# Distance attention: the row maxima of four of a tile's 32 heads subtracted on ScalarE

## The chip, the cores and the metric

The kernel runs on one core of a Trainium2 chip. The metric is the time of one execution on the device in microseconds (us). Five engines of the core have instruction streams of their own and meet at semaphores: TensorE (PE in the profile; its weight loads are PEld), VectorE (DVE), ScalarE (ACT), GpSimd (POOL) and SyncE (SP), which issues transfers. TensorE writes to PSUM, the others read from there or work in SBUF.

## What is computed

The program is four layers in a row, each added to its input: an attention with sine scores, a mixture of experts, a second attention with distance embeddings, and the experts again. The input is 8 sequences of 512 rows of 128 numbers. The change is in the third layer alone, which is, cut to what matters:

```
q, k, v = (x @ W.T + b).reshape(B, S, 16, 8) for each of Wq, Wk, Wv      # B = 8, S = 512
pos_emb = dist_emb[MAX_POS - 1 + (pos_q[:, None] - pos_q[None, :])]
scores  = einsum('bqhd,bkhd->bhqk', q, k) / sqrt(8)
scores += einsum('bqhd,qkd->bhqk', q, pos_emb) + einsum('bkhd,qkd->bhqk', k, pos_emb)
probs   = softmax(scores, axis=-1)          # exp(scores - row maximum) / its sum
ctx     = einsum('bhqk,bkhd->bqhd', probs, v)
```

The step of the change is the subtraction of the row maximum in the softmax.

## The kernel before

The distance attention works on tiles: one tile (number `q`, 16 of them, `NQ`) is 128 query rows of two sequences, so 32 heads (`BH`) with 512 scores per row each. The scores of a tile lie in `S`, 128 partitions x 32 heads x 512 float32. A tile has four units `u`, one for each 128 keys. In a unit TensorE makes three kinds of fills in PSUM: the two position terms `r1` and `r2`, four chunks each (L2340), which ScalarE copies to SBUF (`keep`, L2421), and the content term `c`, four chunks of 8 heads each (L2353 and L2356), which VectorE adds to them into `S` (`add`, L2460). VectorE takes the maximum of each chunk (`maximum`, L2467) and, in the last unit of a tile, the maximum over the four units into `m` (L2470).

Then the end of the tile begins, in the list `unit_turned`. The heads go in 16 pairs (`NPAIR`). For pair `j` VectorE subtracts the maximum from the 512 scores of each of the two heads, in place in `S` (`subtract`, L2475); TensorE transposes the pair, eight 128x128 matrices (`turn`, L2365, fill `e`); ScalarE takes the exponential into `W` (`weigh`, L2430); and TensorE multiplies four heads at a time with the values (`values`, L2381, step `pv`). In between stand the `r1` and `r2` chunks of the next unit. The last part of the plan of a tile's end is: `r2[0]`, e8, e9, `pv` 3, `r2[1]`, e10, e11, `pv` 4, `r2[2]`, e12, e13, `r2[3]`, `pv` 5, e14, e15, and then `c[0]` of the next unit. Behind `pv` 3 ScalarE copies half of the accumulated output `psO` to `oS` (`take`, L2438).

The order on each engine is written out by hand: `plan` is the order of TensorE, and ScalarE follows it; `dve_plan` is VectorE's. All fills, whether `r1`, `r2`, `c`, `e` or the transposed output `o`, share the ring `psR` of three slots (`RING = 3`) in the order of the plan. Before a fill TensorE waits until the fill three places before it was taken out, by ScalarE (`act_took`) or by VectorE (`dve_took`):

```
def free_slot(n):
    if n >= RING:
        old = fills[n - RING]
        if old in by_act:
            pe.wait_ge(act_took, by_act[old])
```

`turn` also waits for the subtraction of each head (`shifted`). GpSimd spreads the rows of keys and queries out (`spread`, L2280) and waits for fills of TensorE before it overwrites a buffer; SyncE's loads wait for fills as well. The last tile has no next unit, so its end holds no `r1` and `r2` chunks.

Of the kernel before, what the change touches and what calls it, by code (L numbers as in the profile page):

```python
# [13 lines left out]
ALU = mybir.AluOpType  # L14
ACT = mybir.ActivationFunctionType
AX = mybir.AxisListType

P = 128
# [2028 lines left out]
def distance_attention(nc, sb, ps, sem, a, X, ident, mv, dram):  # L2047
# [5 lines left out]
    BH = NB * H  # L2053
# [6 lines left out]
    NPAIR = BH // 2  # L2060
    RING = 3
    NQUAD = BH // HG
    RING_W = 4
    KS = QT - 1
    KB = 2
# [55 lines left out]
    def dve_turned(u, q):  # L2121
        a, x = chunks("add", u), chunks("max", u)
        s = [("sub", q, j) for j in range(NPAIR)]
        return ([a[0], x[0], s[0], s[1], a[1], s[2], s[3], x[1], a[2], s[4], s[5], x[2], s[6], s[7], a[3],
                 s[8], s[9], x[3]] + s[10:])

    dve_plan = dve_head(0, None)
    for q in range(NQ):
# [44 lines left out]
    with ExitStack() as c:  # L2173
# [6 lines left out]
        S = sb(c, "S", [P, BH, L])  # L2180
        W = sb(c, "W", [P, RING_W, 2, L])
        Vb = sb(c, "Vb", [P, NB, GPB, QT, HG, VW])
        mx = sb(c, "mx", [P, BH, QT])
        m = sb(c, "m", [P, BH])
        rec = sb(c, "drec", [P, H])
        stats = sb(c, "d_stats", [P, NT, 6])
        oS = sb(c, "oS", [P, L])
# [20 lines left out]
        maxed = sem(c, "maxed")  # L2208
        m_ready = sem(c, "m_ready")
        shifted = sem(c, "shifted")  # L2210
        pv = sem(c, "pv")
        psO_clear = sem(c, "psO_clear")
        o_taken = sem(c, "o_taken")
# [6 lines left out]
        def _(sp):  # L2220
# [18 lines left out]
            def load_v(g):  # L2239
                if g:  # L2240
                    sp.wait_ge(pv, g * QT * NQUAD)
                for i in range(NB):
# [69 lines left out]
        def _(pe):  # L2312
# [47 lines left out]
            def turn(q, j):  # L2360
                slot = free_slot(fill["e", q, j])
                for i in range(2):
                    pe.wait_ge(shifted, q * BH + 2 * j + i + 1)
                    for kt in range(QT):
                        mm = pe.matmul(slot[:, i, kt * P:(kt + 1) * P], S[:, 2 * j + i, kt * P:(kt + 1) * P],  # L2365
                                       ident[:], start=(kt == 0), stop=True, is_transpose=True,
                                       skip_group_check=True)
                mm.then_inc(filled, 1)
# [39 lines left out]
        @block.scalar  # L2408
        def _(act):

            def keep(kind, u, k):
                n = fill[kind, u, k]
                act.wait_ge(filled, n + 1)
                kt = tile_of(u)
                if kind == "r1":
                    if u % QT == QT - 1:
                        act.wait_ge(dve_took, by_dve["c", u - QT + 1, 3])
                    dst = first(u)
                else:
                    dst = r1[:, 1, :, :] if u % QT == 0 else S[:, :, kt * P:(kt + 1) * P]  # L2420
                act.copy(dst[:, :, k * CP:(k + 1) * CP],  # L2421
                         psR[:, n % RING, :, :].rearrange("p a (n h) -> p h (a n)", h=BH)).then_inc(act_took, 1)

            def weigh(q, j):
                n = fill["e", q, j]
                act.wait_ge(filled, n + 1)
                pair = q * NPAIR + j
                if pair >= RING_W:
                    act.wait_ge(pv, (pair - RING_W) // 2 + 1)
                act.activation(W[:, pair % RING_W, :, :].rearrange("p a n -> p (a n)"),  # L2430
                               psR[:, n % RING, :, :].rearrange("p a n -> p (a n)"),
                               ACT.Exp, scale=1.0 / SHARP).then_inc(act_took, 1)

            def take(q, i):
                if q or i:
                    act.wait_ge(filled, fill["o", q - (i == 0), 1 - i] + 1)
                act.wait_ge(pv, q * NQUAD + (i + 1) * GPB)
                act.copy(oS[:], psO[:, i, :, :].rearrange("p g n -> p (g n)")).then_inc(o_taken, 1)  # L2438

            for kind, i, k in plan:  # L2440
                if kind in ("r1", "r2"):
                    keep(kind, i, k)
                elif kind == "e":
                    weigh(i, k)
                elif kind == "pv" and k % GPB == GPB - 1:
                    take(i, k // GPB)

        @block.vector
        def _(dve):

            def add(u, k):
                kt = tile_of(u)
                hs = slice(k * HB, (k + 1) * HB)
                part = S[:, hs, kt * P:(kt + 1) * P]
                second = r1[:, 1, hs, :] if u % QT == 0 else part
                n = fill["c", u, k]
                dve.wait_ge(filled, n + 1)
                if k == 0:
                    dve.wait_ge(act_took, by_act["r2", u, CH - 1])
                dve.tensor_tensor(part, psR[:, n % RING, :, :].rearrange("p a (h n) -> p (a h) n", n=P), second,  # L2460
                                  ALU.add).then_inc(dve_took, 1)

            def maximum(u, k):
                q, kt = u // QT, tile_of(u)
                hs = slice(k * HB, (k + 1) * HB)
                dve.wait_ge(dve_took, by_dve["c", u, k])
                dve.tensor_reduce(mx[:, hs, kt], S[:, hs, kt * P:(kt + 1) * P], AX.X, ALU.max).then_inc(maxed, 1)  # L2467
                if u % QT == QT - 1:
                    dve.wait_ge(maxed, 4 * u + k + 1)
                    dve.tensor_reduce(m[:, hs], mx[:, hs, :], AX.X, ALU.max).then_inc(m_ready, 1)  # L2470

            def subtract(q, j):
                dve.wait_ge(m_ready, 4 * q + j // 4 + 1)
                for h in (2 * j, 2 * j + 1):
                    dve.tensor_scalar(S[:, h, :], S[:, h, :], m[:, h:h + 1], None, ALU.subtract).then_inc(shifted, 1)  # L2475

            def row_tile(n):
                q, i = divmod(n, NB)
                return (q // QT * NB + i) * QT + q % QT

            def measure(n):
                dve.wait_ge(dve_took, by_dve["o", n // NB, n % NB])
                dve.bn_stats(stats[:, row_tile(n), :], X[:, row_tile(n), :]).then_inc(stat, 1)

            def gather_stats(n):
                dve.wait_ge(stat, n + 1)
                dve.bn_aggr(mv[:, row_tile(n), :], stats[:, row_tile(n), :]).then_inc(aggr, 1)

            def context(q, i):
                at = (q * NB + i) * 2  # L2490
                if at >= 2:
                    measure(at // 2 - 1)
                if at >= 4:
                    gather_stats(at // 2 - 2)
                b, qt = q // QT * NB + i, q % QT
                n = fill["o", q, i]
                out = psR[:, n % RING, 0, :].rearrange("p (h n) -> p h n", n=P // HG)
                dve.wait_ge(filled, n + 1)
                dve.reciprocal(rec[:], out[:, :, HD]).then_inc(ctx_step, 1)
                dve.wait_ge(ctx_step, at + 1)  # L2500
                dve.tensor_tensor(out[:, :, 0:HD], out[:, :, 0:HD],
                                  rec[:].rearrange("p (h a) -> p h a", a=1).to_broadcast((P, H, HD)),
                                  ALU.mult).then_inc(ctx_step, 1)
                dve.wait_ge(ctx_step, at + 2)
                dve.tensor_tensor(X[:, b * QT + qt, :].rearrange("p (h d) -> p h d", d=HD),
                                  X[:, b * QT + qt, :].rearrange("p (h d) -> p h d", d=HD), out[:, :, 0:HD],
                                  ALU.add).then_inc(dve_took, 1)

            dve.memset(qs[32:64, 0, :, :], 0.0).then_inc(rows_zeroed, 1)
            dve.memset(ks[32:64, 0, :, :], 0.0).then_inc(rows_zeroed, 1)  # L2510
            dve.memset(T[:], 0.0).then_inc(rows_zeroed, 1)
            dve.memset(qb[:], 0.0).then_inc(zeroed, 1)
            for i in range(1, KS):
                dve.memset(ks[32:64, i, :, :], 0.0).then_inc(rows_zeroed, 1)
            dve.memset(qs[32:64, 1, :, :], 0.0).then_inc(rows_zeroed, 1)
            dve.memset(psO[:], 0.0).then_inc(psO_clear, 1)
            for kind, i, k in dve_plan:
                if kind == "add":
                    add(i, k)
                elif kind == "max":  # L2520
                    maximum(i, k)
                elif kind == "sub":
                    subtract(i, k)
                else:
                    context(i, k)
            measure(NT - 1)
            for n in (NT - 2, NT - 1):
                gather_stats(n)
# [47 lines left out]
```

## Time and profile before

| | us |
|---|---|
| median of 3 runs | 3664.42 |
| lowest and highest of them | 3663.3 and 3668.3 |
| the profiled execution | 3668.99 |
| its span from first to last instruction | 3666.9 |
| TensorE, VectorE, ScalarE, GpSimd busy | 3165.9, 3000.8, 2661.2, 1014.5 |

The profiled execution is a run of its own, and its time is a little above the median. All rows below are of that execution, and their times count from the start of its span. The distance attention takes the stretch from about 2240 to 3340 us. A matmul's end in the trace is modelled, and instructions of one group overlap a little, so the next start says more about the pace of an engine than the end does. A row of a timeline merges neighbours of one line: "x2" with 1.94 us are two instructions that took 1.94 us from the first one's start to the last one's end.

### The profile page before, as it was taken

What the parts mean: (1) busy time and instruction counts of PE and PEld (TensorE: products, weight loads), DVE (VectorE), ACT (ScalarE), POOL (GpSimd) and SP (SyncE); (2) the same over time, 40 slices, a digit from 0 to 9 for tenths busy, and PEclk for the clock granted to TensorE, in tenths of its full rate; (3) what the DMA queues carried; (4) which work ended last, traced back from release to release, by engine and by line L of the source; (5) the groups of instructions that cost most, each with busy time, mean ns of one, the idle gap of its engine ahead of it and who ended that gap; (6) DMA issues with size and microseconds to landing.
All of it is one profiled execution on the core that took longest, in us unless ns stands there. A gap on an engine that the chain in (4) does not pass through costs nothing. (4 is left out here: it accounts for less than half of the span.)

```text
span 3666.9 us, 70681 instructions
## 1 busy us (share of the span) xinstructions
PE 3165.9 (86%) x26908; PEld 2012.6 (55%) x26908; DVE 3000.8 (82%) x4156; ACT 2661.2 (73%) x2309; POOL 1014.5 (28%) x1009
## 2 busy tenths in 40 slices
PE   4799999999999999999889735998998998998892
PEld 2233333333333333333568724887887888887791
DVE  8899999999999999999664555878788788786552
ACT  3799999999999999999443324766776776774341
POOL 2111111111111111111215355245245335330436
PEclk9899999999999999999889867999999999998896
DMA  4789898898888998898422245113112122112122
GB/s 154 287 335 344 335 341 334 340 343 339 334 342 336 344 339 335 342 344 337 170 78 57 60 146 116 28 28 51 28 34 46 28 37 43 28 19 76 47 61 67
DMA packets 311301, 683.31 MB, mean 186 GB/s; under 512 B 155393, under 2 KB 228578, under 8 KB 310530
## 3 DMA queue, kind: packets, MB, share of 16 engines
q1 hardware_dynamic: 302338, 661.80, 52.0%
q0 software_dynamic: 8704, 17.84, 2.1%
q8 instruction: 188, 3.08, 0.4%
q14 instruction: 71, 0.58, 0.1%
HBM read 90.66 MB, written 52.10 MB: 39 GB/s over the span
## 5 line engine op out<-in xcount | busy, mean ns | idle before, releaser
L1000 PE MATMUL psA<-wave,diag 128*128 128x512 f32 x2560 | 1171.4, 605 | 81.7 <-DVE score L1169 64.7
L1069 ACT ACTIVATE wave<-wave 128x2048 f32<-128x2048 int32 x640 | 1187.1, 1907 | 44.7 <-DMA wave<-score 36.7
L1000 PEld LDWEIGHTS psA<-wave,diag 128*128 128x128 f32 x2560 | 467.3, 190 | 688.9 <-issue 532.9
L932 POOL TENSOR_TENSOR diag<-ident,par 128x128 f32<-128x128 f32 x384 | 142.6, 399 | 1270.7 <-PE psA L1000 1269.7
L1122 DVE TENSOR_SCALAR score<-s,par 128x2048 int32<-128x2048 int32 x384 | 480.4, 1278 | 6.7 <-DMA wave<-score 6.5
L2280 POOL COPY kb<-ks 48x1024 bf16<-48x1024 bf16 x160 | 320.9, 2006 | 568.0 <-PE psR L2340 393.0
L1169 DVE SCALAR_TENSOR_TENSOR score<-wave,par,score 128x1024 f32<-128x1024 f32 x384 | 469.6, 1277 | 0.0
L1169 DVE SCALAR_TENSOR_TENSOR score<-wave,par,psA 128x1024 f32<-128x1024 f32 x256 | 315.6, 1273 | 46.5 <-PE psA L1000 46.4
L2430 ACT ACTIVATE W<-psR 128x1024 f32<-128x1024 f32 x256 | 249.5, 1024 | 132.9 <-PE psR L2365 132.9
L2421 ACT COPY r<-psR 128x1024 f32<-128x1024 f32 x256 | 248.7, 1021 | 100.4 <-PE psR L2340 100.3
L2467 DVE TENSOR_REDUCE mx<-S 128x8 f32<-128x1024 f32 x256 | 305.4, 1214 | 2.2
L2460 DVE TENSOR_TENSOR S<-psR,S 128x1024 f32<-128x1024 f32 x192 | 234.4, 1221 | 56.0 <-PE psR L2356 55.7
L2365 PE MATMUL psR<-ident,S 128*128 128x128 f32 x2048 | 256.7, 279 | 26.5 <-DVE S L2475 26.5
L1044 ACT ACTIVATE score<-score 128x2048 f32<-128x2048 f32 x130 | 247.9, 1907 | 3.9 <-DVE score L1169 3.9
L2365 PEld LDWEIGHTS psR<-ident,S 128*128 128x128 f32 x2048 | 229.0, 143 | 39.0 <-DVE S L2460 11.2
L2421 ACT COPY S<-psR 128x1024 f32<-128x1024 f32 x192 | 185.5, 1022 | 83.5 <-PE psR L2340 83.5
L2475 DVE TENSOR_SCALAR S<-S,m 128x512 f32<-128x512 f32 x512 | 241.8, 540 | 0.6
L976 PE MATMUL psO<-score,Vg 128*9 128x512 f32 x1056 | 239.5, 596 | 3.0 <-ACT score L1044 3.0
L1034 ACT ACTIVATE s<-psS,par 128x1024 int32<-128x1024 f32 x192 | 212.0, 1104 | 12.5 <-PE psS L959 12.4
L1682 POOL DMA_INDIRECT f_xsS<-xn,f_token x144 | 141.2, 980 | 248.5 <-DVE f_token L1808 130.4
L1903 ACT ACTIVATE f_hT<-f_h 128x512 f32<-128x512 f32 x144 | 90.4, 631 | 163.3 <-DVE f_h L1845 160.3
L2356 PE MATMUL psR<-ident,r 128*128 128x128 f32 x1536 | 204.5, 277 | 0.0
(288 smaller groups left out, 4780.6 us busy)
## 6 DMA issues: line engine op xcount, KB each, us to landing
wave<-score SPq DMA_DIRECT2D x384, 1023.9 KB, 6.4
wave<-s SPq DMA_DIRECT2D x128, 1023.9 KB, 4.7
ks<-kb_parts SPq DMA_DIRECT2D x56, 384.0 KB, 6.2
qs<-qb_parts SPq DMA_DIRECT2D x32, 384.0 KB, 6.3
ys<-f_ys SPq DMA_DIRECT2D x36, 256.0 KB
wave_out<-og SPq DMA_DIRECT2D x33, 256.0 KB, 7.2
o<-wave_out SPq DMA_DIRECT2D x8, 1024.0 KB, 9.3
qp<-qa_parts SPq DMA_DIRECT2D x32, 192.0 KB, 6.4
```

The lines of the kernel that those rows point to most:

```text
L976: mm = pe.matmul(psO[row:row + VW, :], Vg[:, slot ^ 1, kt, h, 0:VW], score[:, slot * HG + h, kt * L:(kt + 1) * L], start=(kt == 0), stop=( ...
L1000: mm = pe.matmul(psA[:, kt, :], diag[:, h % 2, f, :], wave[:, h % 2, f, kt * L:(kt + 1) * L], start=(f == 0), stop=(f == PE_F - 1 or (h in ...
L1044: act.activation(score[:, at, :], score[:, at, :], ACT.Tanh, scale=0.5).then_inc(weighed, 1)
L1069: act.activation(wave[:, h % 2, f, :], angle[:, h % 2, f, :], ACT.Sin, scale=float(TWO_PI / 2.0 ** 32)).then_inc(sine, 1)
L1122: dve.tensor_scalar(out, src, scalar, par[:, u, row, h * NF + f:h * NF + f + 1], ALU.mult, ALU.add).then_inc(done, 1)
L1169: return dve.scalar_tensor_tensor(out=score[:, u * HG + h, cols], in0=wave[:, h % 2, f, cols], scalar=par[:, u, 1, h * NF + f:h * NF + f + ...
L2280: pool.tensor_copy(dst[rows, pairs, odd, :], src[rows, :, :].rearrange("r h (n two) -> r n h two", two=2)[:, pairs, :, odd]).then_inc(read ...
L2365: mm = pe.matmul(slot[:, i, kt * P:(kt + 1) * P], S[:, 2 * j + i, kt * P:(kt + 1) * P], ident[:], start=(kt == 0), stop=True, is_transpose ...
L2421: act.copy(dst[:, :, k * CP:(k + 1) * CP], psR[:, n % RING, :, :].rearrange("p a (n h) -> p h (a n)", h=BH)).then_inc(act_took, 1)
L2430: act.activation(W[:, pair % RING_W, :, :].rearrange("p a n -> p (a n)"), psR[:, n % RING, :, :].rearrange("p a n -> p (a n)"), ACT.Exp, s ...
L2467: dve.tensor_reduce(mx[:, hs, kt], S[:, hs, kt * P:(kt + 1) * P], AX.X, ALU.max).then_inc(maxed, 1)
L2475: dve.tensor_scalar(S[:, h, :], S[:, h, :], m[:, h:h + 1], None, ALU.subtract).then_inc(shifted, 1)
```

## The change

Two of the 16 pairs, 12 and 13, that is heads 24 to 27, leave VectorE's list. VectorE gets one small instruction behind the last maximum of a tile, which writes the negated maxima of these four heads into a new buffer `minus_m`. ScalarE, behind its tenth exponential (`k == 9`) and ahead of the copy of `psO`, waits for it and runs four Identity activations with these numbers as the bias, in place in `S`. TensorE's transposes of these two pairs wait for ScalarE's semaphore `act_shifted` in place of VectorE's `shifted`. VectorE writes `minus_m` for the next tile only after ScalarE has done with this tile's.

```diff
+    ACT_PAIRS = (12, 13)
+    BY_DVE = BH - 2 * len(ACT_PAIRS)
...
-                 s[8], s[9], x[3]] + s[10:])
+                 s[8], s[9], x[3]] + [s[j] for j in range(10, NPAIR) if j not in ACT_PAIRS])
...
                 for i in range(2):
-                    pe.wait_ge(shifted, q * BH + 2 * j + i + 1)
+                    if j in ACT_PAIRS:
+                        pe.wait_ge(act_shifted, (q * len(ACT_PAIRS) + ACT_PAIRS.index(j)) * 2 + i + 1)
+                    else:
+                        pe.wait_ge(shifted, q * BY_DVE + 2 * (j - sum(1 for p in ACT_PAIRS if p < j)) + i + 1)
...
+            def subtract(q):
+                act.wait_ge(minus_ready, q + 1)
+                for n in range(2 * len(ACT_PAIRS)):
+                    h = 2 * ACT_PAIRS[0] + n
+                    act.activation(S[:, h, :], S[:, h, :], ACT.Identity, bias=minus[:, n:n + 1]
+                                   ).then_inc(act_shifted, 1)
...
                     weigh(i, k)
+                    if k == 9:
+                        subtract(i)
...
                     dve.tensor_reduce(m[:, hs], mx[:, hs, :], AX.X, ALU.max).then_inc(m_ready, 1)
+                    if k == 3:
+                        dve.wait_ge(m_ready, 4 * q + 4)
+                        if q:
+                            dve.wait_ge(act_shifted, 2 * len(ACT_PAIRS) * q)
+                        dve.tensor_scalar(minus[:], m[:, 2 * ACT_PAIRS[0]:2 * ACT_PAIRS[-1] + 2], -1.0, None,
+                                          ALU.mult).then_inc(minus_ready, 1)
```

Two places show how the order moves. The first is ScalarE at the end of a tile, before the change: the ten exponentials e0 to e9 with the copy of `r2[0]` between them, the copy of `psO`, and the rest of the tile's end with the copies of `r2[1]` to `r2[3]`.

```order
L2430 ACTIVATE W<-psR 128x1024 x8
L2421 COPY r<-psR 128x32x32
L2430 ACTIVATE W<-psR 128x1024 x2
L2438 COPY oS<-psDO 128x512
L2421 COPY r<-psR 128x32x32
L2430 ACTIVATE W<-psR 128x1024 x2
L2421 COPY r<-psR 128x32x32
L2430 ACTIVATE W<-psR 128x1024 x2
L2421 COPY r<-psR 128x32x32
L2430 ACTIVATE W<-psR 128x1024 x2
```

And the same place now, where the lines of the changed file are a few numbers higher (L2438 is the exponential, L2429 the kept copy, L2453 the copy of `psO`):

```order
L2438 ACTIVATE W<-psR 128x1024 x8
L2429 COPY r<-psR 128x32x32
L2438 ACTIVATE W<-psR 128x1024 x2
L2446 ACTIVATE S<-S,minus_m 128x512 x4
L2453 COPY oS<-psDO 128x512
L2429 COPY r<-psR 128x32x32
L2438 ACTIVATE W<-psR 128x1024 x2
L2429 COPY r<-psR 128x32x32
L2438 ACTIVATE W<-psR 128x1024 x2
L2429 COPY r<-psR 128x32x32
L2438 ACTIVATE W<-psR 128x1024 x2
```

Four Identities stand between e9 and the copy of `psO`; nothing else on ScalarE changes its place.

The second is VectorE from the last add of a tile to the first add of the next one, before the change: L2460 is an add, L2475 a subtraction, L2467 and L2470 the maxima.

```order
L2460 TENSOR_TENSOR S<-psR,S 128x8x128
L2475 TENSOR_SCALAR S<-S,m 128x512 x4
L2467 TENSOR_REDUCE mx<-S 128x8
L2470 TENSOR_REDUCE m<-mx 128x8
L2475 TENSOR_SCALAR S<-S,m 128x512 x12
L2460 TENSOR_TENSOR S<-psR,r 128x8x128
```

And now, where L2477 is the add, L2498 the subtraction, L2484 and L2487 the maxima:

```order
L2477 TENSOR_TENSOR S<-psR,S 128x8x128
L2498 TENSOR_SCALAR S<-S,m 128x512 x4
L2484 TENSOR_REDUCE mx<-S 128x8
L2487 TENSOR_REDUCE m<-mx 128x8
L2492 TENSOR_SCALAR minus_m<-m 128x4
L2498 TENSOR_SCALAR S<-S,m 128x512 x8
L2477 TENSOR_TENSOR S<-psR,r 128x8x128
```

The run of twelve subtractions behind the last maximum has become one small product and eight subtractions, those of pairs 10, 11, 14 and 15. TensorE's order is the same in both.

## Rows read from the trace of the kernel before

**Rows 1.** The page: busy us, share of the span, instructions of each engine.

```profile
PE 3165.9 (86%) x26908; PEld 2012.6 (55%) x26908; DVE 3000.8 (82%) x4156; ACT 2661.2 (73%) x2309; POOL 1014.5 (28%) x1009
```

**Rows 2.** Busy time by stretch: us, each engine busy (instructions), clock, DMA, GB/s.

```profile
2711.00:2725.67 14.67, 14.67 (x276) 13.23 (x272) 7.08 (x18) 12.92 (x15) 4.00 (x3) 1.00 0.32 48
```

**Rows 3.** Timeline of VectorE: start, us, engine, line, operation, [idle before <- what ended it].

```profile
2660.15 1.22 DVE L2460 TENSOR_TENSOR S<-psR,r 128x1024 f32<-128x1024 f32 x1 [7.56 <-PE psR L2356]
...
2713.28 4.83 DVE L2475 TENSOR_SCALAR S<-S,m 128x512 f32<-128x512 f32 x12
2725.67 1.23 DVE L2460 TENSOR_TENSOR S<-psR,r 128x1024 f32<-128x1024 f32 x1 [7.56 <-PE psR L2356]
```

**Rows 4.** Timeline of TensorE at the same tile's end.

```profile
2718.53 0.64 PE L2340 MATMUL psR<-kb,T 112*128 112x64 bf16 x16
2719.00 1.94 PE L2365 MATMUL psR<-ident,S 128*128 128x128 f32 x16
2720.78 0.63 PE L2340 MATMUL psR<-kb,T 112*128 112x64 bf16 x16
...
2724.14 0.61 PE L2353 MATMUL psR<-ks,qs 112*128 112x128 bf16 x8
```

**Rows 5.** Timeline of ScalarE at the same tile's end.

```profile
2713.43 1.94 ACT L2430 ACTIVATE W<-psR 128x1024 f32<-128x1024 f32 x2
2715.37 0.59 ACT L2438 COPY oS<-psDO 128x512 f32<-128x512 f32 x1
2715.86 1.02 ACT L2421 COPY r<-psR 128x1024 f32<-128x1024 f32 x1
2716.77 1.95 ACT L2430 ACTIVATE W<-psR 128x1024 f32<-128x1024 f32 x2
2719.20 1.01 ACT L2421 COPY r<-psR 128x1024 f32<-128x1024 f32 x1 [0.49 <-PE psR L2340]
...
2723.47 1.94 ACT L2430 ACTIVATE W<-psR 128x1024 f32<-128x1024 f32 x2 [0.50 <-PE psR L2365]
2727.71 1.01 ACT L2421 COPY S<-psR 128x1024 f32<-128x1024 f32 x1 [2.31 <-PE psR L2340]
```

**Rows 6.** TensorE's waits from 2250 to 3330: total us, times, longest.

```profile
PE psR L2365 <- DVE S L2475: 26.5, 31, 2.2
```

**Rows 7.** Groups by line: busy us, mean ns of one, idle before.

```profile
L2470 DVE TENSOR_REDUCE m<-mx 128x8 f32<-128x32 f32 x64 | 11.9, 186 | 2.2
```

**Rows 8.** ScalarE elsewhere: two groups by line, then rows of its timeline.

```profile
L1903 ACT ACTIVATE f_hT<-f_h 128x512 f32<-128x512 f32 x144 | 90.4, 631 | 163.3 <-DVE f_h L1845 160.3 <-issue 2.5
L1055 ACT ACTIVATE og<-psO,half_v 128x512 f32<-128x512 f32 x33 | 22.6, 684 | 5.1 <-PE psO L976 5.1
...
1942.51 1.15 ACT L1903 ACTIVATE f_hT<-f_h 128x512 f32<-128x512 f32 x2
...
324.10 0.69 ACT L1055 ACTIVATE og<-psO,half_v 128x512 f32<-128x512 f32 x1
324.67 5.51 ACT L1069 ACTIVATE wave<-wave 128x2048 f32<-128x2048 int32 x3
```

**Rows 9.** Timeline, a wait of TensorE for a slot that ScalarE empties.

```profile
2670.61 2.85 ACT L2421 COPY S<-psR 128x1024 f32<-128x1024 f32 x3
...
2672.69 0.61 PE L2353 MATMUL psR<-ks,qs 112*128 112x128 bf16 x8 [0.29 <-ACT S L2421]
```

**Rows 10.** Timeline of ScalarE in the last tile's end.

```profile
3330.34 1.94 ACT L2430 ACTIVATE W<-psR 128x1024 f32<-128x1024 f32 x2 [0.95 <-PE psR L2365]
```

**Rows 11.** Busy time by stretch, columns as in rows 2, around another tile's subtractions.

```profile
2765.00:2769.00 4.00, 1.28 (x8) 0.81 (x8) 4.00 (x3) 1.02 (x1) 3.88 (x3) 1.00 0.01 2
2769.00:2773.00 4.00, 2.77 (x16) 2.01 (x17) 4.00 (x3) 0.76 (x1) 3.88 (x3) 0.54 0.00 0
2773.00:2777.00 4.00, 3.49 (x19) 3.25 (x16) 4.00 (x3) 0.73 (x2) 3.94 (x2) 0.60 0.00 0
2777.00:2780.00 3.00, 2.06 (x40) 1.64 (x40) 2.96 (x5) 1.58 (x2) 0.01 (x1) 1.00 0.00 0
```

More of the change, by code:

```diff
@@ L2184, in distance_attention @@
         m = sb(c, "m", [P, BH])
+        minus = sb(c, "minus_m", [P, 2 * len(ACT_PAIRS)])
         rec = sb(c, "drec", [P, H])
@@ L2210, in distance_attention @@
         shifted = sem(c, "shifted")
+        minus_ready = sem(c, "minus_ready")
+        act_shifted = sem(c, "act_shifted")
         pv = sem(c, "pv")
```

## The prediction, made before the changed kernel ran

> **What bounds the kernel now.** I read the page's busy times first, then the busy times of one stretch, then the timelines of that stretch on the three engines, and last the waits. Over the span TensorE is busy 86%, VectorE 82%, ScalarE 73% [rows 1]. These are averages over stages; the change touches one stage, the distance attention, where 16 tiles follow one another, and of each tile only its end. There, from 2711.00 to 2725.67 us, TensorE is busy all 14.67 us, VectorE 7.08 and ScalarE 12.92 [rows 2]. So at the place of the change TensorE sets the pace, ScalarE is full but for 1.75 us, and VectorE has half its time free.
>
> The timelines say who could hold whom. VectorE issues its last twelve subtractions in one run, 2713.28 to 2718.11, and then stands idle for 7.56 us until TensorE has the next content chunk [rows 3]. TensorE runs through: the kept chunk r2[2] at 2718.53, e12 and e13 (the turns of pairs 12 and 13) from 2719.00, r2[3] at 2720.78, the next unit's c[0] at 2724.14 [rows 4]. ScalarE follows each fill at once: it takes r2[2] at 2719.20, when TensorE's 0.64 us are just over [rows 4, 5]. It works in the plan's order: e8 and e9, the copy of psO, r2[1], e10, e11, r2[2], e12, e13, r2[3], e14, e15. Its idle gaps there are 0.49 us before r2[2], 0.50 before e14 and 2.31 behind e15 [rows 5].
>
> The coupling is the ring psR with three slots: TensorE may fill a slot only when the fill three before it has been taken. So r2[2] waits for r2[1], e12 for e10, e13 for e11, r2[3] for r2[2], c[0] for r2[3]. In the trace none of these waits binds here.
>
> **What is taken from VectorE.** Four subtractions of 128x512 per tile. Twelve take 4.83 us [rows 3], 0.40 us each, so 1.6 us of VectorE per tile. They lie at the end of the run ahead of the 7.56 us gap: VectorE only stands idle 1.6 us longer. Pairs 14 and 15 come that much sooner, and TensorE does not want them before e14, behind 2720.78. I cost this part at nothing; what covers it is the gap. TensorE's waits for a subtraction in the whole stage come to 26.5 us in 31 waits [rows 6]; none lies in the stretch shown, where TensorE has no gap [rows 2].
>
> **What is added on VectorE.** One product of 128x4 behind the last maximum. The nearest row is the 128x8 maximum of maxima, 186 ns [rows 7]. It lies in a stretch where VectorE is half free, so nothing. It carries two waits. The one on ScalarE's subtractions of the tile before is met long before; behind it stand pairs 10, 11, 14, 15 and the next tile's adds. The other is on VectorE's own maximum. The result is there at about 2713.28 + 0.19 = 2713.5, while ScalarE asks for it at 2715.3, so ScalarE's new wait has 1.8 us to spare; behind that wait stand all its later copies and exponentials, and so TensorE.
>
> **What is added on ScalarE.** Four Identities of 128x512 with a bias per partition, in place in SBUF, behind e9. No row shows this form, so I bound the distance from one to the next. From above: an ACTIVATE with SBUF input and constant bias takes 631 ns, one with a bias operand and PSUM input 684 [rows 8]; with both, and nothing overlapped, about 0.72. From below: the copy of psO at 2715.37 is followed by the next at 2715.86, 0.49 later [rows 5]. Nearer than these are two steps: two ACTIVATEs from SBUF take 1.15 us together, so the second starts 1.15 - 0.63 = 0.52 after the first; and the one with a bias operand at 324.10 is followed at 324.67, 0.57 later, 0.08 more than the plain copy's 0.49 [rows 8]. I take 0.52 + 0.08 = 0.60, four of them 2.40 us; bounds 1.96 and 2.88.
>
> The Trainium skill, "ScalarE: Activation LUTs", section "What ACT_TABLE_LOAD costs", prices an ACTIVATE with a bias operand at 280 ns + 0.833 ns a column and the overlap of two at 93 ns; an estimate from it is 4 x 0.614 = 2.46 us, which would make the sum below 20.4 us; no run here shows the form yet.
>
> **Replayed against the ring.** The pair e8, e9 starts at 2713.43 and takes 1.94, one exponential 1.02, so without a wait the next instruction starts at 2713.43 + 0.92 + 0.92 = 2715.27. With 2.40 us of subtractions the psO copy starts at 2717.67, r2[1] 0.49 later at 2718.16 (was 2715.86) and is taken at 2719.18. From start to start a copy holds ScalarE 0.91 (r2[1] at 2715.86, e10 at 2716.77) and an exponential 0.92: e10 is taken at 2720.09, e11 at 2721.01, r2[2] at 2721.93. From a slot taken to TensorE's next matmul I use 0.15 us: of three copies from 2670.61 (2.85 us) the second ends at 2672.54, and the matmul that waited for it starts at 2672.69 [rows 9].
>
> TensorE fills r2[1], e10, e11 as before, for it is those three slots ahead, and does its weighted values until 2718.53. Then r2[2] cannot start before 2719.18 + 0.15 = 2719.33 (0.80 late), e12 not before 2720.09 + 0.15 = 2720.24 (1.24 late), e13 at 2721.16, and r2[3] not before 2721.93 + 0.15 = 2722.08, where it was 2720.78: **1.30 us late**. Behind that the ring holds nobody: e12 is taken by 2722.86 and e14 comes at 2723.64, r2[3] is taken by 2724.70 and c[0] comes at 2725.44. So of 2.40 us inserted, 1.10 are absorbed by the ring's lead and the two idle gaps, and 1.30 reach c[0].
>
> From c[0] on the delay is passed on whole. VectorE's 7.56 us idle end with c[0]; GpSimd's spreads wait for r2[3] of this unit and the loads for fills of TensorE, so they shift with it and keep their distance; ScalarE has its 2.31 us gap there and brings no arrears into the next tile. The tile thus gets 1.30 us longer. The 16th tile has no kept chunks in its end, and ScalarE idles 0.95 us before each pair of exponentials there [rows 10], so I leave it at nothing. Sum: 15 x 1.30 = **19.5 us**. By the bounds: 1.96 us inserted gives 1.30 - 0.44 = 0.86 and 12.9 us; 2.88 gives 1.78 and 26.7 us. The profiled execution, 3668.99 us (span 3666.9 and 2.1 around it), would be 3688.5. It lies 4.6 us over the median of the runs, 3664.42, from which I forecast 3664.4 + 19.5 = 3684 us, between 3677 and 3691.
>
> **The rivals.**
> *Hidden.* ScalarE's idle time from e9 to the next unit's first copy is 0.49 + 0.50 + 2.31 = 3.30 us [rows 5], more than 2.40. If TensorE could run ahead as far as it likes, all would be absorbed and the time stay at 3664. For it: the arithmetic of busy times. Against it: 2.31 of the 3.30 lie behind e15, and the ring lets TensorE lead by three fills only. It holds from the point at which the four cost under about 1.1 us, that is 0.28 each, and every row of that size is above 0.49. Chance 0.08.
>
> *Faster: VectorE's run of subtractions sets the end of the tile.* If TensorE waited for pairs 12 to 15, taking four subtractions away would give 1.6 us a tile, 16 x 1.6 = 26 us: 3638. It decides where the subtraction of pair 13 ends later than TensorE reaches e13. The 26.5 us of waits on that line [rows 6] speak for it; against it, the eighth of the twelve ends at 2713.28 + 3.2 = 2716.5, and e12 begins at 2719.00 with TensorE busy throughout [rows 2, 4]. The Trainium skill, "Perfetto Trace Analysis", section "Optimizing Scalar/DVE Operations", says that work may go to ScalarE when VectorE is saturated, though VectorE is faster at it where a faster mode exists; by the first half this rival would win, and the trace shows VectorE half free at that place. Chance 0.05.
>
> *The clock falls.* TensorE gets new gaps of 0.80 and 0.44 us in each tile. From 2765 to 2769 it was busy 1.28 of 4.00 us, and for the next 8 us the granted clock was 0.54 and 0.60, close to the lower level, 1.2 GHz, where it stood at 1.00 (2.4 GHz) before. If that came in each tile, some 8 x 0.43 = 3.4 us more, it would be 3664.4 + 19.5 + 51 = 3735. Against it: from 2777 to 2780 TensorE was busy 2.06 of 3.00 us and the clock stood at 1.00 [rows 11]. Chance 0.06.
>
> **How the numbers follow.** The forecast has 0.81, hidden 0.08, faster 0.05, clock 0.06. The predicted time is the forecast's, 3684. Its bounds reach from 3677 to 3691; the runs shown spread over 5 us, so I widen by 3 to 4 us to 3674 and 3695, which leaves out the three rivals, about 0.2. A measurement of this kernel can tell about 0.2%, 7 us, from no change: slower by more than that are the forecast with its whole range and the clock, 0.87; within it hidden, 0.08; faster 0.05.
>
> **What would show it.** In the changed kernel's profile the four Identities should start some 0.60 us apart right behind e9, without a wait for VectorE; TensorE should have new gaps of about 0.8 us before r2[2] and 0.4 before e12, both ended by ScalarE; VectorE's idle time at the tile's end should grow from 7.56 to about 10.3 us (1.6 taken away, 0.2 added, 1.3 of delay); and the first add should come every 66.8 us instead of 65.5 (2660.15 to 2725.67) [rows 3]. The prediction is wrong if TensorE has no gap there, if ScalarE waits for the negated maxima, or if the clock of that stretch is below 1.00.

## The result, and the profile after

| | us |
|---|---|
| before, median of 10 runs (3658.24 to 3671.25) | 3666.74 |
| changed kernel, median of 9 runs (3680.83 to 3690.9) | 3685.51 |
| ratio, with its 95% interval | 1.0055 (1.0044 to 1.0065) |

The change makes the kernel slower by 0.55%, 18.8 us by the medians and 16 to 24 us by the interval. The forecast was 19.5 us and 3684.

First the page, busy us and share of the span, of the changed kernel:

```profile
span 3684.1 us, 70712 instructions
PE 3169.7 (86%) x26908; PEld 2012.1 (55%) x26908; DVE 2978.7 (81%) x4108; ACT 2696.8 (73%) x2373; POOL 1022.8 (28%) x1009
```

VectorE has 22 us less work than in [rows 1] and ScalarE 36 us more; TensorE's work is the same to 4 us, and yet the span is 17 us longer. Averages do not say where. The busy times of the same 14.67 us of a tile's end as in [rows 2], counted from the same instruction, do:

```profile
2717.18:2731.85 14.67, 13.73 (x261) 12.17 (x254) 5.66 (x14) 14.15 (x19) 2.81 (x2) 1.00 0.31 48
```

TensorE was busy all 14.67 us there and now has 0.94 us without work; ScalarE went from 12.92 to 14.15, nearly full. The clock is at 1.00, the higher level, as before. The timeline of ScalarE at this place, start, us, engine, line, operation, where L2446 is an Identity, L2453 the copy of `psO`, L2429 a kept chunk and L2438 an exponential:

```profile
2719.62 1.95 ACT L2438 ACTIVATE W<-psR 128x1024 f32<-128x1024 f32 x2
2721.44 2.56 ACT L2446 ACTIVATE S<-S,minus_m 128x512 f32<-128x512 f32 x4
2723.89 0.58 ACT L2453 COPY oS<-psDO 128x512 f32<-128x512 f32 x1
2724.36 1.03 ACT L2429 COPY r<-psR 128x1024 f32<-128x1024 f32 x1
2725.26 1.97 ACT L2438 ACTIVATE W<-psR 128x1024 f32<-128x1024 f32 x2
2727.08 1.06 ACT L2429 COPY r<-psR 128x1024 f32<-128x1024 f32 x1
```

No instruction here has a bracket for idle time: the gap of 0.49 us before r2[2] in [rows 5] is gone. The four Identities take 2721.44 to 2723.89, 2.45 us, and start without a wait for the negated maxima. TensorE beside it:

```profile
2721.85 1.95 PE L2373 MATMUL psR<-ident,S 128*128 128x128 f32 x16
2723.73 1.06 PE L2389 MATMUL psDO<-W,Vb 128*9 128x128 f32 x32
2725.44 0.64 PE L2345 MATMUL psR<-kb,T 112*128 112x64 bf16 x16 [0.66 <-ACT r L2429]
2726.37 2.01 PE L2373 MATMUL psR<-ident,S 128*128 128x128 f32 x16 [0.28 <-ACT W L2438]
2728.21 0.63 PE L2345 MATMUL psR<-kb,T 112*128 112x64 bf16 x16
```

These are the rows that answer to [rows 4], and they begin with e10 and e11. Before the change that pair of turns stood here:

```profile
2715.66 1.95 PE L2365 MATMUL psR<-ident,S 128*128 128x128 f32 x16
```

From e10 to r2[3] it took 5.12 us before (2715.66 to 2720.78) and takes 6.36 now, 1.24 more. Two new gaps stand there, before r2[2] and before e12, and both were ended by ScalarE taking a slot of the ring out. The waits of the whole stage show them once in each tile but the last, total us and times:

```profile
PE psR L2345 <- ACT r L2429: 10.1, 15, 0.7
PE psR L2373 <- ACT W L2438: 4.0, 15, 0.3
```

VectorE, last, where the bracket answers to that in [rows 3]:

```profile
2666.33 1.22 DVE L2477 TENSOR_TENSOR S<-psR,r 128x1024 f32<-128x1024 f32 x1 [10.19 <-PE psR L2361]
...
2719.66 3.25 DVE L2498 TENSOR_SCALAR S<-S,m 128x512 f32<-128x512 f32 x8
2733.10 1.22 DVE L2477 TENSOR_TENSOR S<-psR,r 128x1024 f32<-128x1024 f32 x1 [10.19 <-PE psR L2361]
```

The run of subtractions is 1.6 us shorter, and VectorE idles 10.19 us in place of 7.56: the work taken from it became idle time. From first add to first add a tile takes 66.77 us (2666.33 to 2733.10) where it took 65.52.

### The profile page after: what moved, and what is told of

The parts are those of the page before. It is cut to its first block and busy times, and to the rows that moved or that the text cites. A ratio compares the mean times of both kernels' runs of the same rounds, so it can differ in the third digit from the quotient of the medians.

```text
span 3684.1 us, 70712 instructions
## 1 busy us (share of the span) xinstructions
PE 3169.7 (86%) x26908; PEld 2012.1 (55%) x26908; DVE 2978.7 (81%) x4108; ACT 2696.8 (73%) x2373; POOL 1022.8 (28%) x1009
## 5 line engine op out<-in xcount | busy, mean ns | idle before, releaser
L2438 ACT ACTIVATE W<-psR 128x1024 f32<-128x1024 f32 x256 | 250.5, 1033 | 123.8 <-PE psR L2373 123.5
L2429 ACT COPY r<-psR 128x1024 f32<-128x1024 f32 x256 | 250.2, 1027 | 94.2 <-PE psR L2345 94.2
L2484 DVE TENSOR_REDUCE mx<-S 128x8 f32<-128x1024 f32 x256 | 305.4, 1214 | 2.2
L2477 DVE TENSOR_TENSOR S<-psR,S 128x1024 f32<-128x1024 f32 x192 | 234.5, 1221 | 57.3 <-PE psR L2361 57.3
L2429 ACT COPY S<-psR 128x1024 f32<-128x1024 f32 x192 | 185.6, 1021 | 82.7 <-PE psR L2345 82.7
L2477 DVE TENSOR_TENSOR S<-psR,r 128x1024 f32<-128x1024 f32 x64 | 78.2, 1222 | 179.7 <-PE psR L2361 179.7
L2498 DVE TENSOR_SCALAR S<-S,m 128x512 f32<-128x512 f32 x448 | 216.6, 549 | 0.6
```

What stands on the lines that cost most here:

```text
L2429: act.copy(dst[:, :, k * CP:(k + 1) * CP], psR[:, n % RING, :, :].rearrange("p a (n h) -> p h (a n)", h=BH)).then_inc(act_took, 1)
```

## The experiments

My theory: the cost is that ScalarE empties the ring 2.45 us later, of which the ring's lead and ScalarE's idle gaps take up 1.2, and the rest, 1.24 us, reaches the next unit; VectorE's relief is worth nothing. The rivals: VectorE's side has a part in it; or four Identities on a busy ScalarE cost what they cost wherever they stand and in proportion to their number. All comparisons are with the kernel before, run on the same chip in the same turns; I read each first by its tile time in the trace and then by its ratio. A tile time here is that of a plain tile: tiles 3, 7 and 11 take some 76 us and come at the end, and the first tile varies by more than the effect. Tile 12 takes 0.36 us more than the other plain ones in the trace of the kernel before; the rest of one trace agree to 0.03 us, but for the run with four pairs.

### ScalarE's part alone

```diff
-    BY_DVE = BH - 2 * len(ACT_PAIRS)
+    BY_DVE = BH
...
-                 s[8], s[9], x[3]] + [s[j] for j in range(10, NPAIR) if j not in ACT_PAIRS])
+                 s[8], s[9], x[3]] + s[10:])
...
+        spare = sb(c, "spare", [P, 4, L], U8)
...
-                    act.activation(S[:, h, :], S[:, h, :], ACT.Identity, bias=minus[:, n:n + 1]
+                    act.activation(spare[:, n, :].rearrange("p (a n) -> p a n", a=4), ident[:].rearrange("p (a n) -> p a n", a=1).to_broadcast((P, 4, P)), ACT.Identity, bias=minus[:, n:n + 1]
```

> ScalarE's part alone: VectorE subtracts all 32 heads as before, and ScalarE runs four extra Identities of 128x512 with a bias behind e9, from a constant tile into a spare buffer, which nobody reads. Ring theory (the four Identities hold up the emptying of the ring, the work taken from VectorE is worth nothing): the full cost of the change, +17 to +20 us against the kernel before, a tile of 66.7 to 66.8 us, TensorE's gaps of 0.66 and 0.28 us as in the changed kernel. Rival, the cost comes in part from VectorE's side (the later TensorE waits for other subtractions, or the relief of VectorE gave something back): clearly more or less than that, by over 5 us.

Measured: 3688.33 us against 3673.14, ratio 1.0035 (1.0021 to 1.0049). VectorE's first adds and TensorE's waits in this run:

```profile
2391.04 1.23 DVE L2474 TENSOR_TENSOR S<-psR,r 128x1024 f32<-128x1024 f32 x1 [8.59 <-PE psR L2362]
...
2457.79 1.22 DVE L2474 TENSOR_TENSOR S<-psR,r 128x1024 f32<-128x1024 f32 x1 [8.59 <-PE psR L2362]
```

```profile
PE psR L2346 <- ACT r L2427: 10.1, 15, 0.7
```

A tile takes 66.75 us, and TensorE waits 10.1 us in 15 waits for ScalarE before the kept chunks, both as in the changed kernel to hundredths. The four Identities, which write bytes to the spare buffer here and not float32 to `S`, take 2.45 us as well:

```profile
2446.14 2.56 ACT L2443 ACTIVATE spare<-ident,minus_m 128x512 uint8<-128x512 f32 x4
2448.59 0.59 ACT L2450 COPY oS<-psDO 128x512 f32<-128x512 f32 x1
```

The ratio is the less sharp witness: 15 us by the medians, 8 to 18 by the interval, of which only the upper end meets the 17 to 20 expected. In the trace tiles 1 to 14 together take 16.8 us more than in that of the kernel before, which lies within the interval. By the trace the whole cost of the tiles comes with ScalarE's part, though VectorE does all its old work here.

### VectorE's part alone

```diff
-                    if j in ACT_PAIRS:
-                        pe.wait_ge(act_shifted, (q * len(ACT_PAIRS) + ACT_PAIRS.index(j)) * 2 + i + 1)
-                    else:
+                    if j not in ACT_PAIRS:
...
-                    if k == 9:
-                        subtract(i)
...
-                        if q:
-                            dve.wait_ge(act_shifted, 2 * len(ACT_PAIRS) * q)
```

> VectorE's part alone: its list is that of the changed kernel, 28 subtractions and the product that negates four maxima, and ScalarE runs no Identity; the maxima of heads 24 to 27 are left out, so the result differs there. Ring theory: no change, 0 +- 3 us against the kernel before, VectorE idle 9.0 us (7.56 + 1.6 - 0.2) ahead of each tile's first add. Rival, VectorE's run of subtractions sets the end of a tile: up to 26 us faster.

Measured: 3669.79 us against 3673.14, ratio 0.9989 (0.998 to 0.9999), by the interval between 0 and 7 us faster.

```profile
2392.65 1.22 DVE L2473 TENSOR_TENSOR S<-psR,r 128x1024 f32<-128x1024 f32 x1 [8.95 <-PE psR L2361]
...
2458.17 1.23 DVE L2473 TENSOR_TENSOR S<-psR,r 128x1024 f32<-128x1024 f32 x1 [8.95 <-PE psR L2361]
```

A tile takes 65.52 us, as before, and VectorE idles 8.95 us. What small difference there may be in the time is not in the tiles. The rival of a faster kernel falls: the 1.4 us that VectorE saves (7.56 to 8.95) pass as idle time, none of it reaches TensorE.

### ScalarE's part alone, behind e15

The edit is against the kernel of ScalarE's part alone:

```diff
-                    if k == 9:
+                    if k == 15:
                         subtract(i)
```

> As ScalarE's part alone (four extra Identities into a spare buffer, VectorE subtracts all 32), but behind e15, where ScalarE idles 2.31 us, in place of behind e9. Ring theory: 2.45 us of work in a gap of 2.31 leave 0.0 to 0.15 us a tile, 0 to +2 us in all. Rival, ScalarE's added work costs what it costs wherever it stands (it is full over the tile's end): +17 to +20 us as behind e9.

Measured: 3672.28 us against 3673.14, ratio 0.9998 (0.9988 to 1.0009).

```profile
2383.68 1.23 DVE L2474 TENSOR_TENSOR S<-psR,r 128x1024 f32<-128x1024 f32 x1 [7.37 <-PE psR L2362]
...
2449.19 1.22 DVE L2474 TENSOR_TENSOR S<-psR,r 128x1024 f32<-128x1024 f32 x1 [7.36 <-PE psR L2362]
```

A tile takes 65.51 us. This is the sharpest contrast: the same four instructions with the same operands, once behind e9 and once behind e15, cost 1.23 us a tile there and nothing here. The work itself costs nothing; its place does.

### The change with pairs 10 and 11, behind e5

```diff
-    ACT_PAIRS = (12, 13)
+    ACT_PAIRS = (10, 11)
...
-                    if k == 9:
+                    if k == 5:
                         subtract(i)
...
-                    if k == 3:
-                        dve.wait_ge(m_ready, 4 * q + 4)
+                    if k == 2:
+                        dve.wait_ge(m_ready, 4 * q + 3)
```

> The change with other pairs at another place: ScalarE subtracts the maxima of pairs 10 and 11 (heads 20 to 23) behind e5, where it idles 2.23 us before e6, and VectorE the other 28; the negated maxima are made behind the third chunk's maximum. Ring theory: 2.45 us in a gap of 2.23 make e6 up to 0.2 us late, which the 0.50 us gap before r2[0] takes up again: 0 to +2 us against the kernel before. Rival, four subtractions on ScalarE cost 1.2 us a tile wherever they stand: +17 to +20 us.

Measured: 3670.77 us against 3673.14, ratio 0.9992 (0.9982 to 1.0002). ScalarE around the new place:

```profile
2703.10 2.56 ACT L2446 ACTIVATE S<-S,minus_m 128x512 f32<-128x512 f32 x4
2705.55 1.94 ACT L2438 ACTIVATE W<-psR 128x1024 f32<-128x1024 f32 x2
2707.89 1.01 ACT L2429 COPY r<-psR 128x1024 f32<-128x1024 f32 x1 [0.40 <-PE psR L2345]
```

The gap of 2.23 us that stood before e6 is filled, and the next gap, before r2[0], has shrunk from 0.50 to 0.40 us. There the delay has been taken up: a tile takes 65.52 us. The same amount of real subtraction moved to ScalarE is free at this place, and it brings nothing either, since VectorE's relief is worth nothing.

### One pair, and four pairs

```diff
-    ACT_PAIRS = (12, 13)
+    ACT_PAIRS = (13,)
```

> The change with one pair in place of two: ScalarE subtracts the maxima of pair 13 alone (heads 26 and 27) behind e9. Ring theory: 1.23 us inserted, of which the lead of the ring and the idle gaps take up some 1.2, so 0 to 0.15 us a tile and 0 to +2 us against the kernel before. Rival, the cost is in proportion to the work on ScalarE: half of the change's, +9 us.

Measured: 3663.78 us against 3662.58, ratio 1.0008 (0.9999 to 1.0016), and 65.55 us a tile, 0.03 more than before. Half the work costs a fortieth of the delay, so the cost is not in proportion: the first 1.2 us are absorbed, where the replay had 1.10.

```diff
-    ACT_PAIRS = (12, 13)
+    ACT_PAIRS = (12, 13, 14, 15)
```

> The change with four pairs in place of two: ScalarE subtracts the maxima of pairs 12 to 15 (heads 24 to 31) behind e9, eight Identities. Ring theory: 4.9 us inserted, all beyond 1.2 us reaches the next unit: 3.7 us a tile, 15 x 3.7 = 55 us and 2 to 3 us in the last tile, +55 to +60 us against the kernel before. Rival, the cost is in proportion to the work: twice the change's, +38 us. More than 60 if the longer gaps lower TensorE's clock.

Measured: 3755.83 us against 3662.58, ratio 1.0255 (1.0240 to 1.0270), some 93 us, far more than either theory gave. TensorE at the place and the busy times of the stretches around it:

```profile
2385.60 1.03 PE L2345 MATMUL psR<-kb,T 112*128 112x64 bf16 x16 [3.09 <-ACT r L2429]
2386.53 3.68 PE L2373 MATMUL psR<-ident,S 128*128 128x128 f32 x16
2389.99 1.06 PE L2345 MATMUL psR<-kb,T 112*128 112x64 bf16 x16
...
2394.07 0.61 PE L2358 MATMUL psR<-ks,qs 112*128 112x128 bf16 x8
```

```profile
2382.00:2386.00 4.00, 0.91 (x28) 0.62 (x18) 0.00 (x0) 4.00 (x7) 0.00 (x0) 0.85 0.00 0
2386.00:2390.00 4.00, 4.00 (x29) 3.89 (x27) 0.00 (x0) 3.31 (x4) 0.00 (x0) 0.50 0.01 4
2390.00:2394.00 4.00, 4.00 (x65) 3.50 (x64) 0.00 (x0) 2.52 (x3) 2.75 (x2) 0.79 0.00 0
```

The gap before r2[2] is as the ring theory has it, 0.66 + 2.45 = 3.11 expected and 3.09 found. But behind it the granted clock is 0.50 for 4 us, the lower level (1.2 GHz): the turns e12 and e13 take 3.68 us where they took 1.94. Most plain tiles take 71.6 us, 6.1 more than before (tile 8 takes 70.7). Of the 6.1 some 3.2 arise ahead of r2[2] and 2.9 behind it: from r2[2] to c[0] it takes 8.47 us (2385.60 to 2394.07) where it took 5.61 [rows 4]. The ring theory had 3.7 a tile, so about 2.4 are the price of the lower clock. My expectation had named the clock as the way to more than 60 us, without a price for it. The proportional rival, +38, falls as well.

### A version that is faster: the tiles in which VectorE is held up

In three of the 16 tiles the shift of work has another worth. There GpSimd copies while VectorE makes its first subtractions, and TensorE waits for these; in [rows 11] TensorE is busy 1.28 of 4.00 us. VectorE's first four subtractions of tile 7 take 8.11 us in the kernel before, where four take 1.67 in a plain tile:

```profile
2762.92 8.11 DVE L2475 TENSOR_SCALAR S<-S,m 128x512 f32<-128x512 f32 x4
```

In these tiles alone ScalarE subtracts pairs 0 to 5:

```diff
+    HELD = (3, 7, 11)
+    ON_ACT = 6
...
+    dve_plan = [s for s in dve_plan if not (s[0] == "sub" and s[1] in HELD and s[2] < ON_ACT)]
...
+            def negate(q, g):
+                act.wait_ge(m_ready, 4 * q + g + 1)
+                act.activation(minus[:, g * HB:(g + 1) * HB], m[:, g * HB:(g + 1) * HB], ACT.Identity, scale=-1.0
+                               ).then_inc(negated, 1)
...
+                if kind == "e" and i in HELD:
+                    if k == 0:
+                        negate(i, 0)
+                        subtract(i, 0)
+                        subtract(i, 1)
+                    if k == 2:
+                        negate(i, 1)
+                    if 2 <= k + 1 < ON_ACT and k:
+                        subtract(i, k + 1)
```

> A version of the kernel before that moves subtractions to ScalarE where VectorE is held up and not elsewhere: in the tiles 3, 7 and 11, in which GpSimd copies for 16 us beside VectorE's first subtractions and each of these takes 2 us in place of 0.4, ScalarE negates the maxima and subtracts pairs 0 to 5, VectorE the rest; the other 13 tiles are as before. These three tiles take 76.0 us where the others take 65.5. Ring theory and rows: ScalarE idles over 3 us before each of the first three exponentials there, twelve Identities at 0.61 us fit beside them, and e6 starts some 6 us sooner: 15 to 20 us faster than the kernel before. Rival, ScalarE's Identities are held up by GpSimd's copies as VectorE's subtractions are, or ScalarE becomes the bound of these tiles: 0 to +10 us.

Measured: 3646.95 us against 3662.58, ratio 0.9955 (0.9939 to 0.9970), 15.6 us faster by the medians. GpSimd, VectorE and ScalarE in tile 7 of this run:

```profile
2755.10 16.54 POOL L2291 COPY kb<-ks 48x1024 bf16<-48x1024 bf16 x8
...
2766.24 6.07 DVE L2509 TENSOR_SCALAR S<-S,m 128x512 f32<-128x512 f32 x4
...
2774.64 1.66 DVE L2509 TENSOR_SCALAR S<-S,m 128x512 f32<-128x512 f32 x4
...
2758.99 2.56 ACT L2462 ACTIVATE S<-S,minus_m 128x512 f32<-128x512 f32 x4
2761.45 1.00 ACT L2444 ACTIVATE W<-psR 128x1024 f32<-128x1024 f32 x1
2762.36 1.32 ACT L2462 ACTIVATE S<-S,minus_m 128x512 f32<-128x512 f32 x2
```

Beside the same eight copies of GpSimd four subtractions on VectorE still take 6.07 us, and 1.66 once the copies are over, while four on ScalarE take 2.56, as in the changed kernel. That the copies hold VectorE up is read from this coincidence; no run takes them away. Tile 7 takes 69.74 us in place of 75.91 (2720.22 to 2789.96 here, 2725.67 to 2801.58 before), 6.2 us less. The three held tiles together gain 18.4, and the interval of the ratio, 11 to 22 us, holds that. Not all of it is waiting: in tile 7 the granted clock stays at 1.00 in this run from 2752 to 2776 us, where it fell to 0.54 and 0.60 for 8 us in [rows 11], so the gain includes the clock, and the run does not part the two. This version beats the kernel before and the changed one.

## Why the prediction was right

*Who bounds the place.* Right, as the two contrasts of place show: TensorE runs through there, and only what holds TensorE counts.

*VectorE's part at nothing.* Right: alone it leaves the tile at 65.52 us. The small product took 170 ns, where the row it was sized by had 186.

*The four Identities.* Estimated at 0.60 us from start to start and 2.40 together, bounds 1.96 to 2.88; measured 2.45, so 0.61 each. The estimate from the Trainium skill, "ScalarE: Activation LUTs", "What ACT_TABLE_LOAD costs", 2.46 us, agrees with that to 0.01 us. One of them alone lasts 0.73 us in the trace, a little more than the 0.72 that I had as the upper end.

*The replay against the ring.* Its size was right, 1.30 forecast and 1.24 measured from e10 to r2[3], but two of its terms were mis-sized, and their errors partly cancel. I used 0.15 us from the end of ScalarE's copy to TensorE's matmul, from [rows 9]; in the new waits it is 0.05 (the copy of r2[1] ends at 2724.36 + 1.03 = 2725.39, r2[2] starts at 2725.44). The 0.05 us more of the Identities went the other way, and closer steps behind them took up most of it: r2[1] is taken 3.54 us after e10's start, and the replay had 3.52. Counted from the start of e10, r2[2] thus came 0.72 us later than before (2.87 then, 3.59 now) and not 0.80, e12 1.18 and not 1.24, r2[3] 1.24 and not 1.30. So the whole miss arose ahead of r2[2]; the steps behind it, 0.46 and 0.06, are those of the replay to 0.02. The idle times in the brackets, 0.66 and 0.28, are smaller than these delays, as they count from the modelled end of the matmul before. The prediction's gaps of about 0.8 and 0.4 were delays from start to start, and as idle times they were set too high. The order of the waits was right, and the run with one pair showed the absorbed part, about 1.2 us, by itself.

*Passed on whole.* Right but for the last tile: first add to first add takes 1.23 to 1.25 us more in the plain tiles, but for tile 12 with 0.87. In the three held ones the difference is about the same, 1.18 to 1.29 us (77.18 against 75.91 in tile 7). The last tile was left at nothing and had a cost: from its first add to the first instruction behind the stage it went from 68.86 to 69.22 us, 0.36 longer. Tiles 1 to 14 together take 17.0 us more (965.93 against 948.93 from first add to first add); with 0.4 for the last and 1.24 taken for the first it makes 18.6 us. The medians differ by 18.8, and the measured ratio is 16 to 24. What the first tile really got is not shown: from its first add to that of the next it took 69.43 us before and 71.69 in the changed kernel, and 72.07 to 72.29 in runs whose plain tiles are as short as before.

*The rivals.* Hidden: its argument was the sum of ScalarE's gaps, and the run behind e15 shows that the largest of them does hide all the work, only not work that stands ahead of the ring's next copies. Faster: VectorE's part alone shows no shorter tile. The sentence of the Trainium skill, "Perfetto Trace Analysis", "Optimizing Scalar/DVE Operations", that work may go to ScalarE where VectorE is saturated, holds in this kernel where VectorE is held up with TensorE waiting (three tiles, 6.0 to 6.2 us each) and not where its share over the span is high. The clock: at 1.00 in that stretch of the changed kernel, with gaps of 0.66 and 0.28 us; it fell with the gap of 3.09 us of the run with four pairs.

## What to carry to other kernels

Moving work to an engine with idle time is priced at the place where it is put in: follow what stands behind it on that engine up to the next thing that the bounding engine waits for, take off the inserted time the idle gaps on that way and the lead that the buffers between them give, and the rest is lost. An engine's free time over the span, or even behind the place, does not help; the same instructions in a gap ahead of the next handover are free. And look for what is relieved as well: work taken from an engine is worth nothing where that engine then waits anyway.

## What I had not expected of the hardware

A gap of 3.09 us on TensorE cost some 2.4 us a tile more than the ring theory had for it: the granted clock stood at 0.50, the lower level (1.2 GHz), in the next 4 us and at 0.79 in the 4 after that. In [rows 11] it had fallen in a stretch of several gaps of 1.00 to 1.50 us, none as long. And ScalarE's in-place subtractions kept their 0.61 us beside GpSimd's copies, while VectorE's took up to 2.17 us there, against 0.48 in a free stretch. The Trainium skill, "SBUF — State Buffer", section "SBUF: two separate sides", says that VectorE and GpSimd contend for one shared pair of SBUF ports, an exclusive lock, when VectorE's operation runs in a mode that uses two ports, and that ScalarE never waits there. The run with the held tiles agrees, with 2.56 us for four on ScalarE against 6.07 on VectorE beside the same copies. That the subtractions run in such a mode no row says outright; VectorE's adds and maxima kept their 1.22 us beside these copies.
